# The delta rule's output product in three float32r passes, with other queue and ScalarE orders

## The chip, the cores and the metric

One Trainium2 chip, eight cores, one launch. Each core has TensorE (matmuls, called PE in the profile, its weight loads PEld), VectorE (DVE), ScalarE (ACT), GpSimd (POOL) and SyncE (SP), which here only issues transfers. The metric is the device time of the slowest core in microseconds (us); lower is better.

## What is computed

Two transformer layers, each attention and then a feed-forward part, with a layer norm before and behind each. The change touches the first attention, a gated delta rule over B = 2 sequences of T = 1024 tokens, width 256, 16 heads of 128, and the order of two stretches behind it. Cut to what matters:

```python
qkv = silu(causal_conv(x @ W_qkv, conv_w)); q, k, v = split(qkv)     # 4 taps
a, bb, gate = split(x @ W_ab); beta = 2 * sigmoid(bb); g = -exp(A_log) * softplus(a + dt_bias)
q = l2norm(q) / sqrt(128); k = l2norm(k)
for t in range(T):                                                   # per head, S is 128x128
    S = S * exp(g_t); delta = (v_t - k_t @ S) * beta_t
    S = S + outer(k_t, delta); o_t = q_t @ S
o = o * silu(gate)
o = o * rsqrt(mean(o * o) + 1e-5) * o_norm_w
out = o.reshape(B, T, 2048) @ W_o                                    # the output product
x = x + layernorm(out)
x = x + layernorm(ffn(layernorm(x)))      # int32 weights, zero point 128, scales per row
# then a layer of rotary causal attention (16 heads of 16) and a mixture of 16 experts
```

## The kernel before

Four cores work on each sequence; each computes the delta rule over all its tokens and owns a quarter of them at the end. Tokens go in NC = 8 chunks of P = 128, heads in NQ = 4 quartets of U = 4, so there are SLOTS = 32 pairs of a quartet and a chunk. The loop `for s in STEADY` (s = -1 to 28) is a software pipeline in which slot s works on several of them: it projects and convolves pieces for later ones (`project`, `first_tap`, `tap`), prepares the keys, norms and decays of chunk s + 1 (FRONT), inverts the 16x16 diagonal blocks of chunk s on GpSimd (`base_case`), solves the triangular system of chunk s - 1 by levels 4, 5 and 6 (`multiply_at`, `mask_level`, `multiply_tx`, `copy_level`), and applies the state and makes the output of chunk s - 2 (BACK). The slots behind it are written out one by one; DRAIN is 29, s = 33 the last.

The order on each engine is written out by hand, and each engine runs its queue in that order. What an operation needs of another engine it waits for on a semaphore. A `Stage` counts one semaphore over the slots: `x.after(s)` is its value when slot s is done, `x.before(s)` that of the slot before. So an instruction that has to wait also holds all behind it on its engine.

The way of the output in a slot: VectorE makes Z = O * gate (`gate_o`), ScalarE sums its squares (`square_z`), GpSimd makes the factors (`out_factors`), ScalarE scales (`scale_z`, L863), TensorE transposes (`turn_z`, L1433), ScalarE copies the transposed tile with the norm's weight (`copy_zt`, L869, to ZT), and TensorE multiplies by W_o (`output`, L1441: four float32 products of 128x128 by 128x256, one a head, summed in PSUM bank 7). A float32 product shows as two records. VectorE adds the bank to the sum (`add_out`, L1108), and only then may the next slot's keys be turned in that bank. The pieces are convolved by turns in banks 0 and 1: TensorE projects piece i (`project`, L1329, six float32r products: two halves of the width in three passes of high and low parts of weights and rows), ScalarE writes its first tap (`first_tap`, L797), VectorE adds three (L1064), and the bank is free.

The float32r operands are split: ScalarE writes the rounded copy (`lead_of_piece`, `lead_of_gate`), GpSimd the difference (`split_piece`, `split_gate`). The weights of a quartet are reloaded by SyncE once in eight slots: `load_kinds` (nine transfers) and `load_gate` for the next quartet, `load_out` at slot 8 q + 2. Behind slot 29 the first layer's feed-forward part begins between the last slots: `ff.make` casts the int32 weights to float32r (two pieces each for gate, up and down), `ff.n1` merges the delta rule's output into X, which SyncE reloads since its place held the keys of four chunks, in two blocks of four tiles (`dve_merge` waits for `x_again`), norms it and turns it.

`ffn_to_heads` runs the feed-forward part, then projects queries and keys in six items: `rotate(x)` on VectorE, then three bf16 parts of the sum: `cast_hi` (ScalarE), `take_rest` (VectorE), `cast_mid` (ScalarE), `take_lo` (VectorE), and `copy_parts` (ScalarE) puts further copies of them side by side. SyncE moves them to the heads' rows when `copied` and `lo_taken` say so. `n2.act_lay(act, 1)` lays the last four normed tiles, which items 2 to 5 read.

## Time and profile before

| | |
|---|---|
| median of 3 runs | 1061.63 us (1061.49 to 1063.48) |
| the profiled execution's own time | 1061.7 us |
| its span, slowest core (core 5) | 1059.8 us; the cores 1051.8 to 1059.8 |
| busy: PE, PEld, DVE, ACT, POOL | 922.9, 760.7, 686.6, 670.6, 504.5 us |
| mean granted clock of TensorE, core 5 | 0.942 |
| L1441, the output product | 256 records, 63.6 us |
| L869 to L1441, TensorE waiting for ZT | 7.3 us |

The span goes from the first to the last instruction of one profiled execution. Times in the rows are microseconds from the span's start. A busy TensorE is not one at its peak, since matmuls are pipelined and their ends are modelled: what a group of them costs is the time from its start to the start of the next. The granted clock is 1.00 at 2.4 GHz and 0.50 at 1.2 GHz.

### The profile page before, as it was taken

How to read it: one execution, taken by the hardware profiler on the slowest of the kernel's cores; microseconds unless marked ns; L12 is line 12 of the kernel's file. 1: busy time of each engine (PE TensorE's matmuls, PEld its weight loads, DVE VectorE, ACT ScalarE, POOL GpSimd, SP SyncE). 2: the span in 40 equal slices, each digit the busy share in tenths (PEclk: the TensorE clock that was granted, in tenths of full speed). 3: DMA queues.
4: the chain of work that ended last, by engine and by line, in shares of the span. 5: the costliest groups of instructions: out<-in, count | busy, mean ns of one | idle time of the engine just before them, and what ended most of it. 6: DMA issues, size and time to landing. Idle time of an engine off the chain costs nothing. (4 is left out here: it accounts for less than half of the span.)

```text
span 1059.8 us, 27812 instructions; the slowest of 8 cores (1051.8 to 1059.8 us)
## 1 busy us (share of the span) xinstructions
PE 922.9 (87%) x10036; PEld 760.7 (72%) x10036; DVE 686.6 (65%) x1799; ACT 670.6 (63%) x2005; POOL 504.5 (48%) x1410
## 2 busy tenths in 40 slices
PE   2787999999999999989899999998859896698697
PEld 2576877888887788878778888886747663344586
DVE  4766667677676777766777677763433745786444
ACT  2565787877878877786877778776634432565111
POOL 3545567754765765574575667557502431000100
PEclk9877999999999999999999999998978998799699
DMA  6202221112242122141212113122220203360600
GB/s 172 62 12 48 56 55 36 35 46 45 57 108 56 35 48 57 36 113 38 54 46 49 45 36 121 45 70 56 51 76 23 79 1 59 72 168 1 179 1 11
DMA packets 142704, 62.46 MB, mean 59 GB/s; under 512 B 62183, under 2 KB 137511, under 8 KB 142568
## 3 DMA queue, kind: packets, MB, share of 16 engines
q1 hardware_dynamic: 140120, 59.09, 22.0%
q10 hardware_dynamic: 2448, 1.60, 0.7%
q8 instruction: 81, 1.33, 0.5%
q14 instruction: 55, 0.45, 0.2%
HBM read 45.29 MB, written 11.27 MB: 53 GB/s over the span
## 5 line engine op out<-in xcount | busy, mean ns | idle before, releaser
L1064 DVE SCALAR_TENSOR_TENSOR dr_conv<-PS,dr_cw,dr_conv 128x256 f32<-128x256 f32 x576 | 276.7, 481 | 75.2 <-ACT dr_conv L797 64.5
L1329 PE MATMUL PS<-dr_Xh,dr_Wp 128*128 128x260 f32 x768 | 194.6, 315 | 10.1 <-DVE dr_conv L1064 9.9
L1329 PEld LDWEIGHTS PS<-dr_Xh,dr_Wp 128*128 128x128 f32 x768 | 138.7, 199 | 15.7 <-issue 11.0
L797 ACT ACTIVATE dr_conv<-PS,dr_cw 128x256 f32<-128x256 f32 x192 | 91.7, 477 | 72.7 <-PE PS L1329 69.4
L627 POOL TENSOR_TENSOR dr_Db<-dr_Db,dr_Dm 32x14 f32<-32x14 f32 (+6 forms) x448 | 114.3, 255 | 35.1
L623 POOL TENSOR_TENSOR dr_Dm<-dr_Db 32x14 f32<-32x14 f32 (+6 forms) x448 | 112.3, 251 | 30.2
L1329 PE MATMUL PS<-dr_Xl,dr_Wp 128*128 128x260 f32 x384 | 112.5, 293 | 0.0
L611 POOL TENSOR_TENSOR dr_Qsq<-dr_QK 128x512 f32<-128x512 f32 x32 | 33.3, 1039 | 158.7 <-ACT dr_QK L808 153.4
L217 POOL TENSOR_TENSOR n_rstd<-n_rstd,half 128x4 f32<-128x4 f32 (+1 forms) x6 | 5.8, 975 | 179.0 <-DVE n_rstd L162 179.0
L1329 PEld LDWEIGHTS PS<-dr_Xl,dr_Wp 128*128 128x128 f32 x384 | 76.6, 199 | 0.1
L1441 PE MATMUL PS<-ff_W,dr_ZT 128*128 128x256 f32 x256 | 63.6, 391 | 7.3 <-ACT dr_ZT L869 7.3
L1346 PE MATMUL PS<-dr_S,dr_QK 128*128 128x128 f32 x512 | 67.0, 287 | 0.4 <-DVE dr_S L1090 0.4
L1397 PE MATMUL PS<-dr_QK 128*128 128x256 f32 x256 | 66.6, 405 | 0.0
L1346 PEld LDWEIGHTS PS<-dr_S,dr_QK 128*128 128x128 f32 x512 | 64.4, 204 | 0.7 <-issue 0.6
L1083 DVE TENSOR_TENSOR dr_Yw<-PS,dr_w 128x512 f32<-128x512 f32 x31 | 21.4, 692 | 60.9 <-ACT dr_RHS_Y L850 60.9
L1441 PEld LDWEIGHTS PS<-ff_W,dr_ZT 128*128 128x128 f32 x256 | 46.1, 189 | 16.2 <-ACT dr_ZT L869 11.0
L644 POOL TENSOR_TENSOR dr_rs<-dr_ss,half 128x4 f32<-128x4 f32 x32 | 43.1, 1347 | 29.5 <-DVE dr_ss L1116 29.5
L1130 DVE SCALAR_TENSOR_TENSOR dr_AM<-PS,dr_negc,dr_Ex 128x256 f32<-128x256 f32 x128 | 52.9, 476 | 4.3 <-PE PS L1397 2.5
L1397 PEld LDWEIGHTS PS<-dr_QK 128*128 128x128 f32 x256 | 48.6, 200 | 7.0
L888 ACT ACTIVATE dr_Xm<-PS 64x128 f32<-64x128 f32 x64 | 16.0, 271 | 57.8 <-PE PS L1499 57.8
L1346 PE MATMUL PS<-dr_RHS_Y,dr_Xm 128*128 128x128 f32 x256 | 38.2, 294 | 15.8 <-DVE dr_RHS_Y L1077 12.1
L1146 DVE COPY dr_W<-PS 128x64 f32<-128x64 f32 x64 | 11.7, 220 | 56.0 <-PE PS L1468 55.9
(291 smaller groups left out, 2454.8 us busy)
## 6 DMA issues: line engine op xcount, KB each, us to landing
dr_am<-dr_AM SPq DMA_DIRECT2D x32, 256.0 KB, 2.3
dr_Tm<-dr_t SPq DMA_DIRECT2D x32, 256.0 KB, 3.0
dr_Xm<-dr_x SPq DMA_DIRECT2D x32, 256.0 KB, 3.4
ff_W<-in_L_W_qkv SPq DMA_DIRECT2D x18, 256.0 KB, 6.3
he_ks<-he_KX SPq DMA_DIRECT2D x32, 96.0 KB, 2.6
ex_W_rest<-in_w SPq DMA_DIRECT2D x12, 256.0 KB, 5.7
ff_W<-in_L_W_ab SPq DMA_DIRECT2D x8, 256.0 KB, 4.2
ff_W<-in_L_W_o SPq DMA_DIRECT2D x4, 512.0 KB, 7.6
```

Source lines behind the costliest of these rows:

```text
L611: nc.gpsimd.tensor_tensor(Qsq[:], QK[:, ring(s + 1), 1], QK[:, ring(s + 1), 1], ALU.mult).then_inc(q_squared.sem, 1)
L623: nc.gpsimd.tensor_tensor(prod, D[:, 0:k, k:k + 1].broadcast_to([P // BLK * U, k, n]), D[:, k:k + 1, k + 1:].broadcast_to([P // BLK * U, k ...
L627: nc.gpsimd.tensor_tensor(D[:, 0:k, k + 1:], D[:, 0:k, k + 1:], prod, ALU.add).then_inc(base_steps.sem, 1)
L644: nc.gpsimd.tensor_tensor(rs[:], ss[:], half_u, ALU.pow).then_inc(rs_ready.sem, 1)
L797: nc.scalar.activation(conv[:, pair % 2, kind, u, :], bank[g % 2][:, 1:1 + 2 * P], ACT.Copy, scale=cw[:, pair // (NC // 2) % 2, kind, u, 0 ...
L1064: nc.vector.scalar_tensor_tensor(out, src[:, 1 + j:1 + j + 2 * P], cw[:, pair // (NC // 2) % 2, kind, u, j:j + 1], out, ALU.mult, ALU.add) ...
L1083: nc.vector.tensor_tensor(Yw[:], per_unit(bank[5]), over_columns(w[:, ring(s - 2)]), ALU.mult).then_inc(yw_ready.sem, 1)
L1130: nc.vector.scalar_tensor_tensor(AM[:, ring(s + 1), u, :, :], bank[5 + u // 2][:, o:o + 2 * P].rearrange("p (a n) -> p a n", a=2), negc[:, ...
L1329: last = nc.tensor.matmul(bank[g % 2][:, 0:n], w[:, k, kind, u * DK:(u + 1) * DK], x[:, k, at:at + n], start=(i == 0), stop=(i == 3 * KD - 1))
L1346: last = nc.tensor.matmul(dst[:, u * P:(u + 1) * P], lhs(u), rhs(u), start=True, stop=True)
L1397: last = nc.tensor.matmul(bank[5 + u // 2][:, (u % 2) * 2 * P:(u % 2 + 1) * 2 * P] .rearrange("p (a n) -> p a n", a=2), QK[:, ring(s + 1), ...
L1441: last = nc.tensor.matmul(bank[7][:, 0:D], ZT[:, u, :], Wo[:, u, :], start=(u == 0), stop=(u == U - 1))
```

## The change

The output product takes three passes of float32r, like the projections: W_o is split into Woh (ScalarE, `lead_of_out`) and Wol (GpSimd, in the place of Wo), in slots 2, 10, 18 and 26; z is split into ZTh, which `copy_zt` writes, and ZTl, which a new VectorE operation `zt_rest` takes from the bank. `output` waits for both and does twelve products. For room Qsq and Ex share a tile, Vt shares one with ZTl and Yw one with ZTh, and `squares`, `v_to_silu` and `weigh_y` wait for the other use. `multiply_tx(s, 6)` goes behind the slot's last piece and its `copy_level(s, 6)` to the next slot. On ScalarE `first_tap(s, 3)` goes behind `copy_level(s, 5)` and `copy_zt(s)`, and `copy_y(s)` ahead of `first_tap(s, 0)`. Behind the loop SyncE issues the loads of the down weights and of X's first block ahead of the last inverse, ScalarE makes two pieces of weights a slot, not three, and the rest further on, and TensorE waits for four of them ahead of `ff.up(pe, 0)` and for six ahead of `ff.down(pe, 0)`. In the items ScalarE and VectorE work in another order, and `n2.act_lay(act, 1)` stands right behind `copy_parts(0)`. In the written-out slots `zt_rest` stands ahead of `mask_level(d + 1, 4)`, behind `mask_level(s, 4)` of the next two, and ahead of `gate_o` or `add_out` in the last.

```diff
+        Woh, Wol = sb("Woh", [P, U, D], F32R), tools.at(ffn.base + 4 * 4 * FI, "dr_Wol", [P, U, D], F32R)
...
+        at_vt = tools.fence("dr_Vt_ZTl", 2 * KB, ctx)
+        Vt, ZTl = tools.at(at_vt, "dr_Vt", [P, U, P]), tools.at(at_vt, "dr_ZTl", [P, U, P], F32R)
+        Qsq = Ex = sb("Qsq_Ex", [P, U, P])
...
+        at_yw = tools.fence("dr_Yw_ZTh", 2 * KB, ctx)
+        Yw, ZTh = tools.at(at_yw, "dr_Yw", [P, U, P]), tools.at(at_yw, "dr_ZTh", [P, U, P], F32R)
...
+        out_splits = {q * NC + 2: q for q in range(NQ)}
...
+                        if s == DRAIN + 2:
+                            sp.wait_ge(qk_silu.sem, qk_silu.after(FRONT[1]))
+                            sp.wait_ge(v_silu.sem, v_silu.after(FRONT[1]))
+                            ffn.load(sp, 4)
+                            ffn.load(sp, 5)
+                            rows_again(0)
                         inverse_to_memory(s)
                         inverse_from_memory(s)
...
-                ffn.load(sp, 4)
-                ffn.load(sp, 5)
-                for n, cs in enumerate(NORM_BLOCKS):
-                    sp.wait_ge(su_ready.sem, su_ready.after(BACK[1] - 2 + n))
-                    sp.dma_start(X[:, cs[0]:cs[-1] + 1, :], A_input.rearrange("(c p) d -> p c d", p=P)[:, cs[0]:cs[-1] + 1, :]).then_inc(x_again[n], 16)
+                rows_again(1)
...
+                    pool.wait_ge(am_ready.sem, am_ready.before(s))
+                    pool.wait_ge(w_ready.sem, w_ready.before(s))
...
+                    if s in out_splits:
+                        pool.wait_ge(wo_hi, out_splits[s] + 1)
+                        nc.gpsimd.tensor_tensor(Wol[:], Wo, Woh[:], ALU.subtract).then_inc(wo_split, 1)
...
+                    act.wait_ge(out_ready.sem, out_ready.before(min(s, DRAIN)))
                     nc.scalar.activation(Vt[:], conv[:, pair % 2, 2, :, cols], ACT.Silu).then_inc(v_silu.sem, 1)
...
+                    nc.scalar.activation(ZTh[:], per_unit(bank[7]), ACT.Copy, scale=onorm[:, 0:1]).then_inc(zt_copied.sem, 1)
+
+                def lead_of_out(q):
+                    act.wait_ge(Wo_in, 16 * (q + 1))
+                    nc.scalar.activation(Woh[:], Wo, ACT.Copy).then_inc(wo_hi, 1)
...
                     first_tap(s - 1, PIECES - 1)
+                    if has(SOLVE, s - 1):
+                        copy_level(s - 1, 6)
                     if front:
                         qk_to_silu(s)
                     if back:
                         scale_qs(s)
                     for i in splits(s - 1)[3:]:
                         lead_of_piece(i)
-                    first_tap(s, 0)
                     if back:
                         copy_y(s)
+                    first_tap(s, 0)
                     if front:
                         copy_k(s)
                     if s in gate_splits:
@@ -980,22 +999,23 @@
                         copy_level(s, 4)
                     if front:
                         exp_decays(s)
+                    if s in out_splits:
+                        lead_of_out(out_splits[s])
                     first_tap(s, 2)
                     for i in splits(s)[:3]:
                         lead_of_piece(i)
                     if back:
                         scale_z(s)
-                    first_tap(s, 3)
                     if solve:
                         copy_level(s, 5)
                     if back:
                         copy_zt(s)
+                    first_tap(s, 3)
                     first_tap(s, 4)
-                    if solve:
-                        copy_level(s, 6)
...
-                    ff.make(act, 3 * (s - d - 2))
+                    ff.make(act, 2 * (s - d - 2))
                     copy_level(s, 5)
-                    ff.make(act, 3 * (s - d - 2) + 1)
+                    ff.make(act, 2 * (s - d - 2) + 1)
                     square_z(s)
-                    ff.make(act, 3 * (s - d - 2) + 2)
                     copy_level(s, 6)
                 ff.n1.act_lay(act, 0)
                 scale_qs(d + 4)
+                ff.make(act, 4)
                 copy_y(d + 4)
                 scale_z(d + 3)
                 copy_zt(d + 3)
                 gate_to_silu(d + 4)
+                ff.make(act, 5)
...
                 def weigh_y(s):
                     dve.wait_ge(y_copied.sem, y_copied.after(s))
                     dve.wait_ge(w_ready.sem, w_ready.after(s - 3))
+                    dve.wait_ge(out_ready.sem, out_ready.before(s) if s <= DRAIN + 1 else out_ready.after(s - 2))
                     nc.vector.tensor_tensor(Yw[:], per_unit(bank[5]), over_columns(w[:, ring(s - 2)]), ALU.mult).then_inc(yw_ready.sem, 1)
...
+                def zt_rest(s):
+                    dve.wait_ge(zt_copied.sem, zt_copied.after(s))
+                    nc.vector.scalar_tensor_tensor(ZTl[:], per_unit(bank[7]), onorm[:, 0:1], ZTh[:], ALU.mult, ALU.subtract).then_inc(zt_split.sem, 1)
...
                     convolve(s, 3)
+                    if back:
+                        zt_rest(s)
                     if solve:
                         mask_level(s, 6)
                     tap(s, 4, 1)
...
                 def output(s):
                     q = (s - 2) // NC
-                    pe.wait_ge(zt_copied.sem, zt_copied.after(s))
-                    pe.wait_ge(Wo_in, 16 * (q + 1))
-                    for u in range(U):
-                        last = nc.tensor.matmul(bank[7][:, 0:D], ZT[:, u, :], Wo[:, u, :], start=(u == 0), stop=(u == U - 1))
+                    pe.wait_ge(zt_split.sem, zt_split.after(s))
+                    pe.wait_ge(wo_split, q + 1)
+                    for i, (u, w, z) in enumerate([(u, w, z) for w, z in ((Woh, ZTh), (Wol, ZTh), (Woh, ZTl)) for u in range(U)]):
+                        last = nc.tensor.matmul(bank[7][:, 0:D], z[:, u, :], w[:, u, :], start=(i == 0), stop=(i == 3 * U - 1))
                     last.then_inc(out_ready.sem, 1)
...
                         multiply_at(s, 6)
                     if back:
                         output(s)
+                    project(s, PIECES - 1)
                     if solve:
                         multiply_tx(s, 6)
-                    project(s, PIECES - 1)
 
...
                 cast_hi(0)
                 cast_mid(0)
+                copy_parts(0)
+                n2.act_lay(act, 1)
                 cast_hi(1)
                 cast_mid(1)
-                copy_parts(0)
                 copy_parts(1)
-                n2.act_lay(act, 1)
-                for x in range(2, len(ITEMS)):
+                cast_hi(2)
+                cast_mid(2)
+                for x in range(3, len(ITEMS)):
                     cast_hi(x)
-                    if x > 2:
-                        cast_mid(x - 1)
-                    if x > 3:
-                        copy_parts(x - 2)
-                cast_mid(len(ITEMS) - 1)
-                copy_parts(len(ITEMS) - 2)
+                    copy_parts(x - 1)
+                    cast_mid(x)
                 copy_parts(len(ITEMS) - 1)
...
                 take_rest(1)
                 take_lo(1)
-                for x in range(2, len(ITEMS)):
+                rotate(2)
+                take_rest(2)
+                for x in range(3, len(ITEMS)):
                     rotate(x)
-                    if x > 2:
-                        take_lo(x - 1)
+                    take_lo(x - 1)
                     take_rest(x)
```

## Rows read from the trace of the kernel before

**Rows 1.** TensorE's stretches (width, busy, granted clock, DMA), and its wait near 794.

```profile
415.04:436.91 21.87, 21.23 (x276) 1.00 0.18 43
459.07:485.77 26.70, 22.60 (x276) 0.94 0.48 124
...
794.10:800.90 6.80, 5.18 (x25) 0.50 0.00 1
...
795.72 1.08 PE L237 MATMUL PS<-consts,n_first 128*128 128x128 f32 x4 [2.62 <-DVE fq_XTl L260]
```

**Rows 2.** TensorE in slot 16, in order of time: start, length, line, operation.

```profile
434.24 0.63 PE L1433 MATMUL PS<-consts,dr_OZ 128*128 128x128 f32 x4
...
436.19 0.44 PE L1471 MATMUL PS<-dr_Tm,dr_AM 64*64 64x64 f32 x4 [0.23 <-ACT dr_Xm L885]
436.91 1.99 PE L1441 MATMUL PS<-ff_W,dr_ZT 128*128 128x256 f32 x8 [0.27 <-ACT dr_ZT L869]
438.83 0.68 PE L1499 MATMUL PS<-dr_Xm,dr_W 64*64 64x64 f32 x8
439.44 0.39 PE L1329 MATMUL PS<-dr_Xh,dr_Wp 128*128 128x260 f32 x1
...
440.26 1.95 PE L1346 MATMUL PS<-dr_S,dr_QK 128*128 128x128 f32 x16
...
442.64 0.28 PE L1329 MATMUL PS<-dr_Xh,dr_Wp 128*128 128x260 f32 x1
443.06 1.16 PE L1346 MATMUL PS<-dr_RHS_Y,dr_Xm 128*128 128x128 f32 x8
```

**Rows 3.** ScalarE in the same slot.

```profile
432.81 1.29 ACT L863 ACTIVATE dr_OZ<-dr_OZ,dr_f 128x128 f32<-128x128 f32 x4
...
434.78 0.21 ACT L883 ACTIVATE dr_Tm<-PS 32x64 f32<-32x64 f32 x1
...
436.17 0.69 ACT L869 ACTIVATE dr_ZT<-PS,dr_onorm 128x512 f32<-128x512 f32 x1
436.75 0.47 ACT L797 ACTIVATE dr_conv<-PS,dr_cw 128x256 f32<-128x256 f32 x1
```

**Rows 4.** VectorE in the same slot: the three taps of the fourth piece.

```profile
435.98 1.51 DVE L1064 SCALAR_TENSOR_TENSOR dr_conv<-PS,dr_cw,dr_conv 128x256 f32<-128x256 f32 x3
```

**Rows 5.** Slot 10: W_o's load, its landing, the exponentials; and the gate's copy (slot 17).

```profile
294.25 0.76 SPq L368 DMA_DIRECT2D ff_W<-in_L_W_o  x1
...
DMA to landing us min/median/max: 7.0/7.0/7.0
...
297.18 1.14 ACT L823 ACTIVATE dr_Ex<-PS,dr_vecF 128x128 f32<-128x128 f32 x4
...
446.57 1.05 ACT L905 ACTIVATE dr_Wgh<-ff_W 128x1024 fp32r<-128x1024 f32 x1
```

**Rows 6.** Slots 31 and 32: SyncE, then VectorE, then TensorE.

```profile
764.66 1.59 SPq L605 DMA_DIRECT2D X<-in_x  x1
...
755.63 1.12 DVE L1090 SCALAR_TENSOR_TENSOR dr_S<-dr_S,dr_vecB,PS 128x128 f32<-128x128 f32 x4 [1.25 <-PE PS L1346]
...
773.62 1.67 DVE L173 SCALAR_TENSOR_TENSOR X<-Yt,n_rstd,X 128x256 f32<-128x256 f32 x4 [10.32 <-DMA X<-in_x]
...
778.30 2.08 PE L1346 MATMUL PS<-dr_RHS_Y,dr_Xm 128*128 128x128 f32 x8 [10.96 <-DVE dr_RHS_Y L1077]
```

**Rows 7.** The items and attention's start: VectorE, then TensorE, then SyncE.

```profile
893.83 0.48 DVE L2090 SCALAR_TENSOR_TENSOR fq_QF<-PS,at_bq,ff_W 128x256 f32<-128x256 f32 x1 [7.56 <-PE PS L1981]
...
897.27 0.75 DVE L2090 SCALAR_TENSOR_TENSOR fq_QF<-PS,at_bq,ff_W 128x512 f32<-128x512 f32 x1 [1.19 <-PE PS L1981]
...
888.89 1.09 PE L237 MATMUL PS<-consts,n_late 128*128 128x128 f32 x4 [7.59 <-ACT ff_W L252]
...
913.84 0.91 PE L2242 MATMUL PS<-he_ks,he_qs 100*128 100x512 bf16 x2 [7.96 <-DMA he_ks<-he_KX]
...
909.21 0.57 SPq L1888 DMA_DIRECT2D he_qs<-he_QX  x1
```

More of the change, by code:

```diff
@@ L94, in sb, with fence @@
         return (ctx or self.ctx).enter_context(self.nc.sbuf_tensor(name, shape, dt))
-    def fence(self, name, size):
+    def fence(self, name, size, ctx=None):
         base = self.nc.sbuf_base
-        self.sb(name, [P, size // 4])
+        self.sb(name, [P, size // 4], F32, ctx)
         return base
@@ L340, in delta_rule @@
         Wg_in, wg_hi, wg_split = sem("Wg_in"), sem("wg_hi"), sem("wg_split")
-        Wo_in = sem("Wo_in")
+        Wo_in, wo_hi, wo_split = sem("Wo_in"), sem("wo_hi"), sem("wo_split")
         wab_hi, wab_split = sem("wab_hi"), sem("wab_split")
@@ L396, in delta_rule @@
         conv = common.conv
-        Vt = sb("Vt", [P, U, P])
-        Qsq = sb("Qsq", [P, U, P])
+        at_vt = tools.fence("dr_Vt_ZTl", 2 * KB, ctx)
+        Vt, ZTl = tools.at(at_vt, "dr_Vt", [P, U, P]), tools.at(at_vt, "dr_ZTl", [P, U, P], F32R)
+        Qsq = Ex = sb("Qsq_Ex", [P, U, P])
         ssk = sb("ssk", [P, U])
@@ L405, in delta_rule @@
         negc = sb("negc", [P, U])
-        Ex = sb("Ex", [P, U, P])
         Db2 = sb("Db", [P // BLK * U, 2, BLK, BLK])
@@ L410, in delta_rule @@
         Dm = sb("Dm", [P // BLK * U, BLK * BLK // 4])
-        Yw = sb("Yw", [P, U, P])
+        at_yw = tools.fence("dr_Yw_ZTh", 2 * KB, ctx)
+        Yw, ZTh = tools.at(at_yw, "dr_Yw", [P, U, P]), tools.at(at_yw, "dr_ZTh", [P, U, P], F32R)
         ssz = sb("ssz", [P, U])
@@ L415, in delta_rule @@
         f = sb("f", [P, U])
-        ZT = sb("ZT", [P, U, P])
         half_u = half[:, 0:1].broadcast_to([P, U])
@@ L510, in delta_rule @@
         zt_copied = stage("zt_copied", 1, BACK)
+        zt_split = stage("zt_split", 1, BACK)
         out_ready = stage("out_ready", 1, BACK)
@@ L552, in inverse_from_memory, with rows_again @@
                     sp.dma_start(Xm[:, s % (RING - 1)], whole(A_x)).then_inc(x_in.sem, 16)
+                def rows_again(n):
+                    cs = NORM_BLOCKS[n]
+                    sp.wait_ge(su_ready.sem, su_ready.after(BACK[1] - 2 + n))
+                    sp.dma_start(X[:, cs[0]:cs[-1] + 1, :], A_input.rearrange("(c p) d -> p c d", p=P)[:, cs[0]:cs[-1] + 1, :]).then_inc(x_again[n], 16)
                 for n, cs in enumerate(FIRST_BLOCKS):
@@ L597, in on_sync @@
                             ffn.load(sp, 3)
-                sp.wait_ge(qk_silu.sem, qk_silu.after(FRONT[1]))
-                sp.wait_ge(v_silu.sem, v_silu.after(FRONT[1]))
-                ffn.load(sp, 4)
-                ffn.load(sp, 5)
-                for n, cs in enumerate(NORM_BLOCKS):
-                    sp.wait_ge(su_ready.sem, su_ready.after(BACK[1] - 2 + n))
-                    sp.dma_start(X[:, cs[0]:cs[-1] + 1, :], A_input.rearrange("(c p) d -> p c d", p=P)[:, cs[0]:cs[-1] + 1, :]).then_inc(x_again[n], 16)
+                rows_again(1)
             def on_pool(pool):
@@ L992, in on_act @@
                         copy_zt(s)
+                    first_tap(s, 3)
                     first_tap(s, 4)
-                    if solve:
-                        copy_level(s, 6)
                 d = DRAIN
                 first_tap(d - 1, PIECES - 1)
+                copy_level(d - 1, 6)
                 qk_to_silu(d)
@@ L1272, in on_dve @@
                 make_am(d + 1)
+                zt_rest(d)
                 mask_level(d + 1, 4)
@@ L1289, in on_dve @@
                 mask_level(s, 4)
+                zt_rest(s - 1)
                 gate_o(s)
@@ L1301, in on_dve @@
                 mask_level(s, 4)
+                zt_rest(s - 1)
                 gate_o(s)
@@ L1310, in on_dve @@
                 sum_o(d + 4)
+                zt_rest(d + 3)
                 gate_o(d + 4)
@@ L1314, in on_dve @@
                 ff.gated(dve, 1)
+                zt_rest(d + 4)
                 add_out(d + 4)
@@ L1646, in on_pe @@
                 pe.wait_ge(*ff.n1.is_laid(4))
-                pe.wait_ge(ffn.made, 6)
+                pe.wait_ge(ffn.made, 4)
                 ff.up(pe, 0)
@@ L1654, in on_pe @@
                 pe.wait_ge(gate_silu.sem, gate_silu.after(d + 4))
+                pe.wait_ge(ffn.made, 6)
                 ff.down(pe, 0)
@@ L1666, in __init__ @@
         self.A = A_gate, A_gs, A_up, A_us, A_down, A_dsc
+        self.base = tools.nc.sbuf_base
         self.W = tools.sb("ff_W", [P, self.PIECES, FI], F32)
```

1 line of the change is left out of this document (removed).

## The prediction, made before the changed kernel ran

> **What bounds the kernel now.** I read the page first, then one slot of the loop on each engine in order of time, then the waits, then the places where TensorE stands still for longest.
>
> The delta rule's loop runs from about 100 to 760 us of the span, and all but the first slots hold the same work. From one output product to the next there are 21.87 us, TensorE is busy for 21.23 of them, and its granted clock is 1.00, the 2.4 GHz level [rows 1]. So in this loop each microsecond that TensorE waits is a microsecond of the kernel, unless a later wait shrinks for it. The reader is to see in the slot's rows how close the other engines follow. The transposes of z (`turn_z`) start at 434.24. ScalarE has ended `scale_z` at 432.81 + 1.29 = 434.10. The output product starts at 436.91 after a wait for the copied ZT, and the two halves of `multiply_at(s, 6)` already had 0.23 between them [rows 2, 3]. The way is a ring: TensorE up to `project(s, 1)`, ScalarE from `first_tap(s, 1)` to `scale_z`, `turn_z`, ScalarE again, the output product, and TensorE on to the next slot. Anything put between `turn_z` and the output product lengthens every slot.
>
> After the loop TensorE stands still at three places that matter here. In slot 32 it waits 10.96 us for the right sides. VectorE has them queued behind the merge of the first normalization block, and that waited for the reload of X, issued at 764.66, 9 us after the last reader of its place was done (VectorE takes its result at 755.63) [rows 6]. Behind the feed-forward layer VectorE starts on item 2 at 893.83, since TensorE waited 7.59 us, to 888.89, until ScalarE laid the first two of the last four normed tiles, and TensorE starts attention at 913.84 after 7.96 us for the first heads' keys, issued from 909.21 [rows 7].
>
> **The change in the loop: what it adds.** `output(s)` now waits for `zt_split`, thus for `zt_rest(s)` on VectorE, and this stands behind all three taps of `convolve(s, 3)`. Their first tap, `first_tap(s, 3)`, has moved on ScalarE behind `copy_level(s, 5)` and `copy_zt(s)`. Step by step from the end of `scale_z` at 434.10: level 5's six copies take 436.17 - 434.78 = 1.39 and end at 435.5 (their products were done before, so nothing holds them); `copy_zt` holds ScalarE for 436.75 - 436.17 = 0.58, to 436.1, and the transposes end at 434.24 + 0.63, in time; `first_tap(s, 3)` takes 0.47, to 436.6 [rows 2, 3]. VectorE had its three taps at 435.98, for 1.51; they now end at 438.1 [rows 4]. `zt_rest` is a scalar_tensor_tensor over 128x512 with an operand in PSUM. The loop has none; the nearest, at 897.27, took 0.75 [rows 7], and it can hardly be under the 0.69 of the ScalarE copy over the same tile [rows 3], so 0.7 to 0.8, taken 0.75. With 0.05 for a semaphore the product starts at 438.9, which is 4.6 after `turn_z` in place of 2.67: 1.9 more. TensorE has work for at most 436.91 - 0.27 - 0.23 - 434.24 = 2.2 of it, so it now stands still for about 2.5 in one piece. If nothing holds the taps behind `copy_zt`, the growth is 1.4; if mask or merge work on VectorE comes between too, 2.3.
>
> **What it takes away.** The four float32 products take 438.83 - 436.91 = 1.92 [rows 2]. They are 16 passes of 256 columns, so 0.12 a pass. Twelve passes of float32r lie between 12 x 256 / 2.4 GHz = 1.28 and 12 x (440.26 - 439.44) / 6 = 1.64, by the sixth piece, whose six products of 260 columns include one start [rows 2]; next to that piece the two share the start, so I take 1.4, 0.5 saved. `multiply_tx(s, 6)` now stands between the sixth piece and `meet_state`, so VectorE finishes piece 5's first taps before the state's products are ready, and the wait of `solve_y` goes: the last product of the piece ahead of it starts at 442.64 and `solve_y` at 443.06, 0.42 apart where 0.2 would do [rows 2]. That is 0.2. `copy_y` ahead of a tap is worth nothing where TensorE has the gate's products to do. Sum per slot: 1.9 - 0.5 - 0.2 = +1.2, in 27 slots (s = 2 to 28) +32.4.
>
> The three waits added for shared tiles (`squares`, `v_to_silu`, `weigh_y`) are met slots ahead or half a slot ahead, and cost nothing; GpSimd, which `squares` holds, is idle there in any case.
>
> **The split of Wo.** `lead_of_out` puts a 128x1024 copy on ScalarE ahead of `scale_z` in four slots; the gate's copy of that shape took 1.05 [rows 5]. ScalarE is on the ring there, so about 0.85 each, 3.4. It also waits for Wo. In slot 10 SyncE issued that load at 294.25, behind the nine loads of the next piece weights, and it landed 7.0 later, at 301.3; ScalarE is through the exponentials at 297.18 + 1.14 = 298.3 [rows 5]. The added wait before the product of the slot before gives 1.9 - 0.7 = 1.2 of this 3.0 back, so 1.8 are left, in slots 10 and 18 (slot 26 has shorter loads ahead): 3.6. Behind `lead_of_out` stand `first_tap(s, 2)`, the taps and `scale_z`, that is, TensorE. Together +7. The bounds are 3 (Wo in time) and 12 (full wait three times). GpSimd's difference ends while TensorE waits for ZT.
>
> **After the loop.** The reload of rows 0 to 3 is queued ahead of `inverse_to_memory(31)` and waits only for `su_ready` of slot 31, met at 755.6. The two loads of the down weights are issued before, so nothing rides along. Issued at 755.6 and with the 9.0 it took (773.62 - 764.66) it lands at 764.6; alone it may take half. VectorE is free for the merge at 763.3. So the chain that starts at 773.62 starts at 763.3 to 764.6 [rows 6]: 9 to 10.3 less. TensorE's products behind it ran at half clock (eight in 2.08 against 1.16 [rows 2, 6]), some 2 more. I take -12. The makes moved out of slot 32 give 1 ahead of `act_lay` and cost 1 after `scale_qs`: 0. `zt_rest` in the last five slots is paid by the shorter products: 0.
>
> For the heads, ScalarE lays the last tiles right after `copy_parts(0)`. The first two transposes wait for it from 888.89 - 7.59 = 881.3; two tiles take about 1.2, and from there the way to item 2 is the present one, 893.83 - 888.89 = 4.9, unless VectorE is still at item 1: 887.4 to 888, 5.8 less. Then each of the last three items saves VectorE about 0.8 of standing behind ScalarE's cast of the item after it, 2.4 in all, and the four loads for the first heads, issued from 909.21 and 4.6 ahead of attention's start, no longer end last but ScalarE's copies do, which gives 1.3 more [rows 7]. -9.5, between -5.8 (the items alone) and -11.
>
> **The clock.** A stand of 2.5 us in every slot is new. In the slot from 459.07 to 485.77 TensorE stood still for 26.70 - 22.60 = 4.1 us, not 0.64, and the mean clock is 0.94: its busy time was 22.60 against 21.23 for the same work [rows 1], so a fall costs 1.4. Another follows a wait of 2.62 that ended at 795.72: from 794.1 to 800.9 the granted clock is 0.50 [rows 1]. So I expect falls in the majority of slots, two of three: 18 x 1.4 = +25; the bounds are 0 and 27 x 1.4 = 38. The Trainium skill says so of loops in general (TensorE: Matmul & The Clock Gate, HAM oscillation): a loop in which TensorE waits once per pass may lose the full clock in each pass. By that rule the time would be at the upper bound, 1118; the trace shows such a fall after a single wait of this length, not yet in a loop.
>
> **Sum.** The profiled execution took 1061.7, of which 1059.8 are span; the median of the runs is 1061.63, the same. 1061.7 + 32.4 + 7 - 12 - 9.5 = 1079.6, and with the falls 1104.6: 1105 us.
>
> **Rivals.**
> - The clock holds: 1080. For it: the fall in slot 18 followed a wait longer than 2.5, and the products after the wait are dense. Against it: the fall after 2.62.
> - The wait hardly grows: then the product saves 0.5 and VectorE's wait 0.2 in 27 slots, and 1061.7 - 19 + 7 - 21.5 = 1028 plus 27 times the growth. It decides at a growth of 1.2 us per slot: under it the kernel is faster. For it: ScalarE and VectorE have idle time in each slot. Against it: the order of both queues, in which every step named has its instruction ahead of it. At a growth of 0.6 it gives 1045.
> - It is worse: the clock falls in every slot, or one of the gains after the loop is lost to another wait, such as the right sides held by the stream of loads: 1118 to 1128.
>
> **How the numbers follow.** Falls in most slots 0.48, with an own range of 1092 to 1117; the clock holds 0.27; worse 0.14; the wait hardly grows 0.11. The range 1070 to 1122 leaves out the case of the wait that hardly grows and half of the worse one, 0.18. A time within 0.2% of before, about what a measurement of this kernel can tell from no change, would need a growth right at 1.2: faster 0.09, same 0.02, slower 0.89.
>
> **What would show it.** From one output product to the next 23.1 us at full clock and about 24.5 with a fall, against 21.87; TensorE's wait before the product put down to the new VectorE instruction, near 2.5; twelve products in 1.4; a granted clock under 1.00 in the loop; ScalarE waiting 2 us for Wo in slots 10 and 18; the wait of 10.96 for the right sides gone; attention 9.5 earlier relative to the end of the feed-forward layer. I am wrong if the three taps do not stand between `copy_zt` and the product in time, or if the float32r passes take much over 0.12 each.

## The result, and the profile after

The changed kernel takes 1133.58 us (median of 4, 1131.06 to 1135.7) against 1062.56 (median of 4, 1061.49 to 1065.39): a ratio of 1.066, 95% interval 1.063 to 1.070. The forecast was 1105 with a range of 1070 to 1122, so the side was right and the size was not. The profiled execution took 1135.7, with a span of 1133.5 on core 5, 73.7 more than the span of before. Medians below leave out executions in which the cores of a die had a lowered clock, and in four runs (float32 behind rest, the tap ahead, the early reload, the heads' order) some cores had it even so, so these are read by their other cores.

The page of the changed kernel, its head and its clock in 40 slices, then the clock of the kernel before:

```profile
span 1133.5 us, 28143 instructions; the slowest of 8 cores (1112.1 to 1133.5 us)
PE 962.8 (85%) x10164; PEld 820.9 (72%) x10164; DVE 714.6 (63%) x1831; ACT 674.8 (60%) x2009; POOL 513.6 (45%) x1414
PEclk8788998888979888899998889988879899789899
L1474 PE MATMUL PS<-dr_Woh,dr_ZTh 128*128 128x256 f32 x128 | 30.7, 375 | 69.9 <-DVE dr_ZTl L1129 67.1
...
PEclk9877999999999999999999999998978998799699
```

The rows of clock digits say it first: 8 in much of the loop, where it was 9 almost throughout. The fourth line has TensorE waiting 67.1 us in all for the new tile. The output product in slot 14, in the order of time (TensorE, then ScalarE, then VectorE; start, length, line, operation), answers to [rows 2 to 4]:

```profile
433.35 0.63 PE L1466 MATMUL PS<-consts,dr_OZ 128*128 128x128 f32 x4
...
434.64 0.68 PE L1504 MATMUL PS<-dr_Tm,dr_AM 64*64 64x64 f32 x8
437.93 1.22 PE L1474 MATMUL PS<-dr_Woh,dr_ZTh 128*128 128x256 f32 x4 [2.62 <-DVE dr_ZTl L1129]
438.95 1.05 PE L1474 MATMUL PS<-dr_Wol,dr_ZTh 128*128 128x256 f32 x4
...
434.61 0.69 ACT L882 ACTIVATE dr_ZTh<-PS,dr_onorm 128x512 fp32r<-128x512 f32 x1
435.20 0.83 ACT L809 ACTIVATE dr_conv<-PS,dr_cw 128x256 f32<-128x256 f32 x2
...
435.70 1.52 DVE L1085 SCALAR_TENSOR_TENSOR dr_conv<-PS,dr_cw,dr_conv 128x256 f32<-128x256 f32 x3 [0.52 <-ACT dr_conv L809]
437.14 0.74 DVE L1129 SCALAR_TENSOR_TENSOR dr_ZTl<-PS,dr_onorm,dr_ZTh 128x512 fp32r<-128x512 f32 x1
```

The reader is to see the chain as forecast: copy of ZTh, first tap, three taps, `zt_rest`, product, 437.93 - 433.35 = 4.6 behind `turn_z`. `zt_rest` takes 0.74, and TensorE stands still for 2.62. What follows is the part that was mis-sized. These are stretches of TensorE on core 5 (width, busy of PE, PEld, DVE, ACT, POOL, then granted clock, DMA share, GB/s): the slot that begins with that product, a stand later in the loop, then two falls of the clock.

```profile
437.93:465.09 27.16, 24.54 (x279) 22.31 (x279) 16.82 (x45) 17.18 (x54) 12.90 (x40) 0.81 0.15 34
514.68:517.30 2.62, 0.00 (x0) 0.00 (x0) 2.13 (x5) 0.72 (x2) 2.62 (x4) 1.00 0.34 103
409.90:420.10 10.20, 9.22 (x45) 8.87 (x46) 5.70 (x15) 3.56 (x6) 4.95 (x8) 0.50 0.30 65
437.20:447.40 10.20, 9.47 (x46) 9.12 (x47) 5.45 (x15) 3.80 (x7) 1.36 (x3) 0.50 0.30 61
```

A slot is 27.16 us where it was 21.87 [rows 1]; a whole stand (the second row) can be at full clock, and the two falls shown begin near the end of one, 1.0 and 0.7 us ahead of the products at 410.9 and 437.9, and last 10.2 us each. In the kernel before the fall of slot 18 lasted 3.4 us (476.7 to 480.1). The rest answers to [rows 5 to 7]: ScalarE's wait for Wo in slot 10, the reload of X and the right sides of slot 32, the start of attention.

```profile
324.87 1.06 ACT L886 ACTIVATE dr_Woh<-ff_W 128x1024 fp32r<-128x1024 f32 x1 [2.85 <-DMA ff_W<-in_L_W_o]
...
855.41 0.37 SPq L560 DMA_DIRECT2D X<-in_x  x1
...
863.09 1.67 DVE L173 SCALAR_TENSOR_TENSOR X<-Yt,n_rstd,X 128x256 f32<-128x256 f32 x4
...
867.77 1.16 PE L1379 MATMUL PS<-dr_RHS_Y,dr_Xm 128*128 128x128 f32 x8 [0.81 <-DVE dr_RHS_Y L1098]
...
988.39 0.91 PE L2276 MATMUL PS<-he_ks,he_qs 100*128 100x512 bf16 x2 [3.72 <-PEq L2757]
```

VectorE now starts the merge of X without a wait, TensorE's wait for the right sides is 0.81 in place of 10.96, and the one ahead of attention 3.72 in place of 7.96.

**Where the 73.7 us are.** Between the starts of output products, before against after, both core 5:

| stretch | before | after | difference |
| --- | --- | --- | --- |
| to slot 2 | 124.4 | 124.6 | +0.3 |
| slot 2 to 28 | 583.4 | 675.1 | +91.7 |
| 28 to 29 | 30.7 | 36.0 | +5.3 |
| 29 to 33 | 75.7 | 65.4 | -10.4 |
| 33 to attention | 99.7 | 87.3 | -12.4 |
| attention on | 146.0 | 145.1 | -0.8 |

One core is no exact measure of the short stretches. Over the eight cores 28 to 29 took 30.7 to 33.1 before and 35.8 to 36.0 after, 29 to 33 took 72.6 to 76.1 and 65.3 to 65.4, and 33 to attention 98.6 to 99.7 and 87.2 to 87.9.

### The profile page after: what moved, and what is told of

Same layout as the page of the kernel before. It is cut to its first block and busy times, and to the rows that moved or that the text cites. A ratio compares the mean times of both kernels' runs of the same rounds, so it can differ in the third digit from the quotient of the medians.

```text
span 1133.5 us, 28143 instructions; the slowest of 8 cores (1112.1 to 1133.5 us)
## 1 busy us (share of the span) xinstructions
PE 962.8 (85%) x10164; PEld 820.9 (72%) x10164; DVE 714.6 (63%) x1831; ACT 674.8 (60%) x2009; POOL 513.6 (45%) x1414
## 5 line engine op out<-in xcount | busy, mean ns | idle before, releaser
L809 ACT ACTIVATE dr_conv<-PS,dr_cw 128x256 f32<-128x256 f32 x192 | 88.1, 474 | 183.3 <-PE PS L1362 182.0
L1362 PEld LDWEIGHTS PS<-dr_Xh,dr_Wp 128*128 128x128 f32 x768 | 152.6, 219 | 18.0 <-issue 15.2
L620 POOL TENSOR_TENSOR dr_Qsq_Ex<-dr_QK 128x512 f32<-128x512 f32 x32 | 33.3, 1039 | 223.5 <-ACT dr_QK L820 223.3
L1379 PE MATMUL PS<-dr_S,dr_QK 128*128 128x128 f32 x512 | 98.0, 369 | 0.4 <-DVE dr_S L1112 0.4
L1379 PEld LDWEIGHTS PS<-dr_S,dr_QK 128*128 128x128 f32 x512 | 90.2, 273 | 3.4 <-issue 0.6
L1474 PE MATMUL PS<-dr_Woh,dr_ZTh 128*128 128x256 f32 x128 | 30.7, 375 | 69.9 <-DVE dr_ZTl L1129 67.1
L1474 PEld LDWEIGHTS PS<-dr_Woh,dr_ZTh 128*128 128x128 f32 x128 | 23.0, 250 | 74.0 <-DVE dr_ZTl L1129 73.8
L1430 PE MATMUL PS<-dr_QK 128*128 128x256 f32 x256 | 65.4, 399 | 0.0
L1105 DVE TENSOR_TENSOR dr_Yw<-PS,dr_w 128x512 f32<-128x512 f32 x31 | 21.5, 692 | 68.2 <-ACT dr_RHS_Y L863 68.1
L1156 DVE SCALAR_TENSOR_TENSOR dr_AM<-PS,dr_negc,dr_Qsq_Ex 128x256 f32<-128x256 f32 x128 | 52.9, 476 | 4.7 <-PE PS L1430 2.9
L1098 DVE SCALAR_TENSOR_TENSOR dr_RHS_Y<-PS,dr_vecB,dr_Vn 128x128 f32<-128x128 f32 x128 | 36.0, 344 | 29.7 <-PE PS L1379 29.7
L856 ACT ACTIVATE ff_W<-PS,dr_vecB 128x128 f32<-128x128 f32 x128 | 36.2, 365 | 24.8 <-PE PS L1379 24.8
L1112 DVE SCALAR_TENSOR_TENSOR dr_S<-dr_S,dr_vecB,PS 128x128 f32<-128x128 f32 x124 | 34.8, 343 | 18.4 <-PE PS L1379 18.4
```

What stands on the lines that cost most here:

```text
L809: nc.scalar.activation(conv[:, pair % 2, kind, u, :], bank[g % 2][:, 1:1 + 2 * P], ACT.Copy, scale=cw[:, pair // (NC // 2) % 2, kind, u, 0 ...
L856: last = nc.scalar.activation(QSg[:, u, :], bank[6][:, u * P:(u + 1) * P], ACT.Copy, scale=vecB[:, s - 2, 1, u:u + 1])
L1098: nc.vector.scalar_tensor_tensor(RHS[:, u, :], bank[5][:, u * P:(u + 1) * P], vecB[:, s - 2, 0, u:u + 1], Vn[:, ring(s - 2), u, :], ALU.mu ...
L1156: nc.vector.scalar_tensor_tensor(AM[:, ring(s + 1), u, :, :], bank[5 + u // 2][:, o:o + 2 * P].rearrange("p (a n) -> p a n", a=2), negc[:, ...
L1362: last = nc.tensor.matmul(bank[g % 2][:, 0:n], w[:, k, kind, u * DK:(u + 1) * DK], x[:, k, at:at + n], start=(i == 0), stop=(i == 3 * KD - 1))
L1379: last = nc.tensor.matmul(dst[:, u * P:(u + 1) * P], lhs(u), rhs(u), start=True, stop=True)
```

## Experiments

Sixteen runs, all timed against the kernel before on the same chip. "Half" is the time at half clock from slot 3 to slot 28, mean of the eight cores of the profiled execution; "falls" are those that begin in the same 25 slots, counted over the eight cores, in brackets those of 10 us and more; "stand" is TensorE's wait ahead of the product in a plain slot; "slot" is one at full clock.

| kernel | us | ratio (95%) | stand | slot | falls | half |
| --- | --- | --- | --- | --- | --- | --- |
| changed | 1133.6 | 1.066 (1.063-1.070) | 2.62 | 22.9 | 139 (65) | 125 |
| wait filled | 1080.5 | 1.015 (1.010-1.021) | 0.43 | 22.9 | 5 (0) | 4 |
| third filled | 1094.6 | 1.031 (1.027-1.034) | 1.75 | 22.9 | 84 (0) | 45 |
| rest after two taps | 1096.2 | 1.030 (1.025-1.034) | 2.10 | 22.4 | 123 (4) | 60 |
| rest after one tap | 1090.2 | 1.027 (1.021-1.032) | 1.58 | 21.9 | 130 (15) | 75 |
| rest first | 1049.7 | 0.985 (0.981-0.989) | 0.83 | 21.3 | 18 (7) | 18 |
| orders alone | 1020.5 | 0.959 (0.954-0.963) | 0 | 21.0 | 5 (0) | 4 |
| float32 behind rest | (1121.7) | 1.048 (1.039-1.057) | 2.62 | 23.2 | 137 (0) | 70 |
| two behind product | 1126.7 | 1.060 (1.057-1.063) | 2.62 | 23.4 | 160 (0) | 87 |
| two before keys | 1140.7 | 1.074 (1.070-1.078) | 2.63 | 23.3 | 128 (50) | 125 |
| two mid-slot | 1123.4 | 1.055 (1.051-1.059) | 2.36 | 22.9 | 121 (38) | 91 |
| two before turn_z | 1107.5 | 1.046 (1.030-1.061) | 2.15 | 22.9 | 110 (0) | 56 |

**Is the loss clock or wait?** Nine products that compute nothing of use go ahead of the output product.

```
         if back:
+            pe.wait_ge(am_ready.sem, am_ready.after(s))
+            for i in range(9):
+                nc.tensor.matmul(bank[6][:, 0:P], ident[:], ident[:], start=True, stop=True)
             output(s)
```

> The changed kernel with nine products of 128x128 float32 that compute nothing of use, put on TensorE ahead of the output product of each slot of the loop; they take some 2.1 of the 2.62 us in which it stood still, and nothing becomes earlier or later by them. Theory A (most of the loss is clock, some 4 us a fall): no or few falls in the loop, 23.3 to 23.8 us a slot, 1065 to 1080 us. Theory B (the slots of 27 us are long through waits, and the lower clock only goes with them): 1120 or more. If a fall costs the 1.4 us predicted: about 1105.

TensorE, and then the slot behind it, in that run (core 5):

```profile
434.95 2.27 PE L1620 MATMUL PS<-consts 128*128 128x128 f32 x18
437.65 0.74 PE L1474 MATMUL PS<-dr_Woh,dr_ZTh 128*128 128x256 f32 x4 [0.43 <-DVE dr_ZTl L1129]
...
437.66:460.57 22.91, 22.49 (x297) 20.27 (x298) 16.82 (x45) 16.87 (x54) 12.90 (x40) 1.00 0.17 41
```

With 243 more products the kernel is 53 us faster, at the 1080 that the rival "the clock holds" gave; with falls at 1.4 us each, as forecast, filling the stand would have left about 1105. Slots 2 to 28 take 610.7 to 611.7 us on the four cores without a fall, against 578.6 to 579.5 on those of the kernel before: +32 for the longer wait, the cheaper product and the split of Wo together. In the changed kernel the same stretch takes 654.4 to 675.1: the clock's share is 43 to 64. Theory A holds.

**How the length of the stand acts.** One run puts three useless products in place of nine, so that the stand shrinks and the product stays as late; two put `zt_rest(s)` ahead of the last tap, or of the last two taps, of piece 3.

```
-    convolve(s, 3)
-    if back:
-        zt_rest(s)
+    tap(s, 3, 1)
+    tap(s, 3, 2)          # or behind zt_rest
+    if back:
+        zt_rest(s)
+    tap(s, 3, 3)
```

> As the filled wait, but with three products in place of nine: TensorE still stands for about 1.9 of the 2.62 us, and the output product starts as late as in the changed kernel. If the length of a fall hangs on the time that TensorE stands in one piece, the falls should now be like those of the run with two taps ahead (3.4 us long and 1.5 us dear, in place of 10.2 long and 4.1 dear), although the product is no earlier: 1095 to 1112 us. If it is the lateness of the product, not the stand, that makes the slots long: 1125 or more. If the last 0.7 us of the stand were all of it: 1080 to 1090.

> The changed kernel with zt_rest(s) ahead of the last of the three taps of piece 3: the wait before the product falls from 2.62 to about 2.15 us. If the clock follows the length of the wait gradually: fewer falls, 1085 to 1110 us. If any wait over some 1.5 us in each slot brings it down as before: 1133 less 27 x 0.48 = 1120. If the falls stop at this length: 1050 to 1070.

> The changed kernel with zt_rest(s) behind the first of the three taps of piece 3: TensorE stands for about 1.6 us before the product. With the full clock a slot is 22.4 - 0.5 = 21.9 us. If the clock now holds in the loop: 1060 to 1068 us (0.5 us a slot over the kernel with zt_rest first, which took 1049.7). If falls of 3.4 us still come in most slots: 1090 or more.

Two slots of the kernel with two taps ahead, one at full clock and one with a fall (core 1):

```profile
201.36:223.75 22.39, 20.30 (x279) 18.19 (x279) 16.72 (x45) 16.86 (x54) 16.18 (x45) 1.00 0.17 42
415.91:439.74 23.83, 21.73 (x279) 19.63 (x279) 16.73 (x45) 16.87 (x54) 12.91 (x40) 0.93 0.16 40
```

A fall there is 3.4 us long and makes the slot 1.4 longer: the price in the prediction. Falls are nearly as frequent there as in the changed kernel (123 and 130 against 139). A third of the wait filled takes 39 us off, though no product is earlier by it. That the clock would hold at a stand of 1.6 was wrong (1090.2, expected 1060 to 1068). The 1096.2 with two taps ahead lies in the range of the gradual theory (1085 to 1110), but not by its cause, fewer falls: at 1.6 to 2.1 most falls stay and are mostly short, and the time at half clock doesn't shrink evenly with the stand (125, 60, 75); only with 0.83 do they all but end.

**The place of zt_rest.** `zt_rest(s)` ahead of `convolve(s, 3)`, nothing else changed (the rows are of core 2):

> The changed kernel with zt_rest(s) ahead of convolve(s, 3) on VectorE. Theory A: the wait before the output product shrinks by the three taps, from 2.62 to about 1.1, the clock falls seldom or never, the slot is 21.5 to 22.3 us: 1035 to 1055 us. Theory B (the three passes and the split, not the place of zt_rest, cost the time): over 1090. Theory C (the wait moves to the sixth piece, whose bank the three taps now free later, and the clock falls all the same): 1070 to 1090.

```profile
439.94 0.74 PE L1474 MATMUL PS<-dr_Woh,dr_ZTh 128*128 128x256 f32 x4 [0.83 <-DVE dr_ZTl L1129]
440.52 0.62 PE L1474 MATMUL PS<-dr_Wol,dr_ZTh 128*128 128x256 f32 x4
440.97 0.63 PE L1474 MATMUL PS<-dr_Woh,dr_ZTl 128*128 128x256 f32 x4
441.47 0.36 PE L1362 MATMUL PS<-dr_Xh,dr_Wp 128*128 128x260 f32 x1
```

84 us less than the changed kernel, by two lines of VectorE's order; theory A. Here the twelve passes take 441.47 - 439.94 = 1.53 at full clock, 0.13 each, 0.4 less than the 1.92 of the float32 product before.

**The orders without the float32r product.** `copy_zt` writes a float32 tile, `output(s)` waits for `zt_copied` and makes the four products of before, and `zt_rest`, `lead_of_out` and the difference of Wo go.

> The changed kernel with its queue, ScalarE and attention orders, but the output product in float32 from one ZT, as before; no zt_rest, no split of Wo. Theory A (the wait of 2.62 us for zt_rest, and the falls of the clock that it brings, are the whole loss): the loop keeps 21.7 to 21.9 us a slot, the gains after the loop stay (21 to 28), so 1033 to 1042 us. Theory B (the new orders themselves lengthen the slot, by first_tap(s, 3) behind copy_zt): 22.5 us or more a slot, 1055 or more.

Its slot (core 0), and the product without a wait:

```profile
403.68:424.72 21.04, 20.81 (x274) 18.26 (x275) 15.89 (x43) 16.94 (x55) 12.92 (x41) 1.00 0.19 45
...
424.00 0.68 PE L1499 MATMUL PS<-dr_Tm,dr_AM 64*64 64x64 f32 x8
424.72 1.13 PE L1469 MATMUL PS<-ff_W,dr_ZTh 128*128 128x256 f32 x4
```

1020.5 us, better than both kernels and 12 under the lowest expected: the orders also shorten the slot by 0.84. The orders are worth 41 us and more, and the float32r product as it was placed costs 113. To see which order shortens the slot, `first_tap(s, 3)` was put back ahead of `copy_level(s, 5)`:

> The kernel with the new orders and the product in float32 (1020.5 us), with first_tap(s, 3) back on ScalarE ahead of copy_level(s, 5) and copy_zt(s). Theory A (that move is what shortens the slot, since multiply_at(s, 6) and the output product then wait for nothing): 21.7 us a slot in place of 21.03, 27 x 0.67 = 18 more: 1036 to 1041. Rival (the gain is from the order of TensorE and of VectorE's taps): 1020 to 1026.

```profile
425.35 0.44 PE L1499 MATMUL PS<-dr_Tm,dr_AM 64*64 64x64 f32 x4 [0.23 <-ACT dr_Xm L899]
426.06 1.13 PE L1469 MATMUL PS<-ff_W,dr_ZTh 128*128 128x256 f32 x4 [0.27 <-ACT dr_ZTh L879]
```

Slots are 21.29 long (core 5), with the waits of 0.23 and 0.27 of [rows 2] back. So that move is worth 0.26 of the 0.84, not 0.67, and neither theory holds by itself, as the 1029.9 us of the run say too; how the other 0.58 divides among TensorE's order, `copy_level(s - 1, 6)` and `copy_y` was not tried.

**Wo.** On the kernel with `zt_rest` first, the load of Wo goes ahead of the nine loads:

```
     if c == 1 and 1 <= q < NQ:
+        sp.wait_ge(out_ready.sem, out_ready.after(s))
+        load_out(sp, q)
         sp.wait_ge(w_split, 3 * U * (q + 1))
```

> The kernel with zt_rest(s) ahead of convolve(s, 3), and the load of Wo for the next quarter issued ahead of the nine loads of the piece weights, some 5 us earlier. Theory A (slots 10, 11, 26 and 27 are 7 us longer twice since ScalarE waits 2.7 us for Wo and the clock falls behind it): 14 us less than the 1049.7 without it, 1033 to 1040. Theory B (the copy and GpSimd's difference of Wo, not the load, cost the time): 1045 or more.

1046.0 (0.984, 0.981 to 0.987): by its ratio no clear gain on the 0.985 without it, and not the 14 us of theory A, so theory B. The product of slot 10 waits all the same (as do the other three behind a split of Wo, 11.1 us in all on core 0), now for GpSimd's difference, which stands behind the small steps of the triangular blocks:

```profile
302.98 2.33 POOL L758 TENSOR_TENSOR dr_Wol<-ff_W,dr_Woh 128x1024 fp32r<-128x1024 f32 x1
...
305.46 0.72 PE L1472 MATMUL PS<-dr_Woh,dr_ZTh 128*128 128x256 f32 x4 [2.79 <-POOL dr_Wol L758]
```

**Can float32r pay in this loop?** On top of that, the product goes to bank 4, and its first eight passes don't wait for `zt_rest`; the mask and `multiply_tx(s, 6)` move too:

> As the kernel with the early Wo, but the output product goes to the bank of the gate (bank 4), its eight passes with ZTh start when ScalarE has copied, and only the four with ZTl wait for zt_rest; mask_level(s, 6) goes ahead of convolve(s, 3), and multiply_tx(s, 6) ahead of the sixth piece. If float32r can pay at all in this loop, it is here: the stand of 0.8 us before the product goes, 0.3 to 0.5 comes ahead of the sixth piece: 20.8 to 21.0 us a slot, 1020 to 1030 us, against 1020.5 with the product in float32. If the sixth piece waits for the late taps instead: 21.3 or more, 1035 or more.

```profile
422.43 0.71 PE L1481 MATMUL PS<-dr_Woh,dr_ZTh 128*128 128x256 f32 x4
...
425.35 0.36 PE L1360 MATMUL PS<-dr_Xh,dr_Wp 128*128 128x260 f32 x1 [0.66 <-DVE dr_conv L1083]
```

1053.8 (0.992, 0.989 to 0.994). The product starts at once, but the sixth piece then waits 0.66 for the taps that come behind `zt_rest` and the mask, and a slot is 21.58. VectorE's 0.7 for `zt_rest` has no idle place there. Of the places tried for it none beats float32 in 1.92 to 2.0 us; that none can is not shown.

**Why the falls last three times as long.** With the stand of 2.62 kept, the product is made in float32 again (it still waits for `zt_rest`, and Wo isn't split):

> The changed kernel with zt_rest(s) and its place kept, but the output product in float32 from ZTh and the unsplit Wo, still held until zt_rest is done: the stand of 2.62 us without the float32r passes. Theory A (the stand alone brings the clock down): falls of some 10 us in most slots as in the changed kernel, slots of 27 us, 1125 to 1145 us less 7 for the split of Wo: 1118 to 1138. Rival (the short float32r passes behind the stand are what keep the clock low for so long): falls of 3.4 us at 1.5 each or none, 1075 to 1105.

The 1121.7 lies in theory A's range, but by cores 2, 3, 6 and 7, which lose 15 to 17 us behind the start of attention (161 in place of 144 to 146); the others end at 1102 to 1107. The loop is alike on all eight, 648.2 to 652.3 from slot 2 to 28 against 654.4 to 675.1: 16 to 18 falls a core, as in the changed kernel, and none of 10 us. So the rival holds in kind. Two slots of core 0 and a fall:

```profile
250.58:273.78 23.20, 20.42 (x275) 18.28 (x276) 16.82 (x45) 16.85 (x54) 12.90 (x40) 0.99 0.16 40
399.96:424.64 24.68, 21.90 (x274) 19.34 (x275) 16.82 (x45) 16.85 (x54) 15.64 (x45) 0.94 0.15 38
399.60:403.00 3.40, 3.04 (x7) 2.48 (x8) 1.78 (x5) 0.00 (x0) 3.10 (x5) 0.50 0.28 29
```

A fall costs 24.68 - 23.20 = 1.5. So the stand alone does not set the loss; but the slot at full clock was longer too, 23.2 against 22.9. Four runs add two products of 128x128 float32 (0.42 us, nothing of use) to the changed kernel, at four places: behind the output product; ahead of `multiply_kq`; ahead of the transposes in `turn_z`; ahead of those in `turn_k`.

> The changed kernel with two products of 128x128 float32 (some 0.42 us, nothing of use) right behind the output product; the stand of 2.62 us and the float32r passes stay. Theory L (what TensorE does just behind the stand decides how soon the full clock is back: short float32r passes hold it off): falls become 3.4 us long for the most part, the time at half clock in the loop goes from 106 to 157 us a core to 60 to 85, and the whole from 1133.6 to 1110 to 1125 though each slot holds 0.42 us more. Theory P (the length of the slot at full clock, 22.9 against 23.2 and more, decides it): the same here.

> The same two products, but in the middle of the slot, ahead of multiply_kq(s), some 13 us behind the stand. Theory L: nothing gained, 106 us or more at half clock in the loop, 1140 to 1147 us. Theory P (the length of the slot): the same as with the two behind the product, 1110 to 1125 us.

> The changed kernel with the same two products right ahead of the transposes of z, on the ring, so that the slot at full clock becomes 23.3 us as with the two behind the product, and the stand of 2.62 us and the float32r passes right behind it stay as they are. Theory L (what TensorE does just behind the stand decides): falls of 10.2 us as in the changed kernel, three or more on most cores, 1135 to 1150 us. Theory P (the length of the slot): no falls of 10.2 us, as in the run with the two behind, 1120 to 1130 us.

> The changed kernel with the same two products ahead of the transposes of the keys, some 9 us behind the output product, where TensorE has no stand that they could fill: the slot at full clock should become 23.3 us and the stand stay at 2.62. Theory L (work right behind the stand decides how long a fall lasts): falls of 10.2 us as in the changed kernel, 1135 to 1150 us. Theory P (the length of the slot): none of 10.2, 1120 to 1130 us.

The middle two (1123.4, which is in the range of theory P, and 1107.5, below both) left the slot at 22.9 and took from the stand (2.36 and 2.15), so they don't part the theories. The first and the last do part them: both have a stand of 2.62 and a slot of 23.3 to 23.4. Two behind the product, then two before the keys (core 5 of each; a slot or a fall a row):

```profile
410.53:433.89 23.36, 20.73 (x284) 18.63 (x284) 16.82 (x45) 16.86 (x54) 15.66 (x44) 0.99 0.16 40
460.60:464.00 3.40, 3.40 (x18) 3.40 (x18) 1.67 (x4) 0.00 (x0) 0.00 (x0) 0.50 0.33 33
433.30:440.10 6.80, 6.21 (x31) 5.87 (x31) 3.37 (x9) 0.79 (x3) 0.00 (x0) 0.50 0.43 91
```

```profile
418.39:441.71 23.32, 20.69 (x284) 18.65 (x284) 16.82 (x45) 16.87 (x54) 15.62 (x44) 0.99 0.17 40
441.71:469.38 27.67, 25.03 (x283) 22.84 (x283) 16.81 (x45) 17.20 (x54) 12.88 (x40) 0.81 0.15 34
441.10:451.30 10.20, 9.59 (x46) 9.24 (x47) 5.33 (x14) 3.93 (x8) 1.41 (x4) 0.50 0.30 61
```

No fall of 10 us in 160 with the two right behind the product, 50 in 128 with the same two 9 us later. The traces show more than the counts, for how long a fall lasts goes with where it begins. In the changed kernel all 63 falls of 10.2 us begin 0.6 to 1.1 us ahead of the product, and of the 26 that begin over 1.0 us behind it 20 last 6.8. With the two before the keys it is the same (49 falls of 10.2 so far ahead; 65 of 67 so far behind last 6.8). With the two right behind the product 43 falls that begin as far ahead last 6.8, none 10.2, and all 22 that begin as far behind last 3.4. So what TensorE does just behind the stand decides how long the half clock lasts, not the length of the slot; what sets where in a slot a fall begins stays open, and with it how many there are of each kind. The whole gains little by it (6.9 us, to 1126.7, where theory L said 1110 to 1125), since there are more falls.

**The gains behind the loop, each alone on the kernel before.**

> The kernel before with the early reload of X alone. As predicted: 12 us less, 1048 to 1051. Rival (the loads of the down weights, now issued earlier, or the right sides, take part of it back): 1053 to 1058.

> The kernel before with the new order of the feed-forward and attention items on ScalarE and VectorE alone. As predicted: 9.5 us less (5.8 to 11), 1051 to 1056; the whole changed kernel shows 12.3 less at this place, which would give 1049.

The reload: slots 29 to 33 take 62.8 to 64.2 us over the eight cores in place of 72.6 to 76.1, 11 less in the mean; the median, 1059.0 (0.993, 0.987 to 0.999), is set by cores 2 and 3 (1059.3 in the trace, where the other six take 1041.5 to 1049.7) and doesn't carry the size. The heads: 1051.4 (0.983, 0.976 to 0.990), and the way from slot 33 to attention is 86.2 to 88.1 in place of 98.6 to 99.7, as in the whole change.

## Why the prediction was off: the price of a fall

- **The chain ahead of the product: right.** 4.6 behind `turn_z`, stand 2.62 (forecast 2.5), `zt_rest` 0.74 (0.75), put down to VectorE. The passes take 0.13 each at full clock, 1.53 in all (1.4), so they save 0.4 and not 0.5. (The forecast's own steps to 438.9 add up to a growth of 2.0, of which it took 1.9; measured 1.9.) At full clock the slot is 22.9, +1.04 (forecast 23.1, +1.2).
- **Wo: too high.** With the wait filled and no fall, a plain slot is 1.0 longer than before, and the ways to the products of slots 10, 18 and 26 are 1.9 to 2.3 longer: 0.9 to 1.3 for each of three copies, 3.1 in all; the forecast had 7 for four. The load was late in slot 10 almost alone (2.85 on core 5, nothing on core 0 of the filled run). GpSimd's difference ended about when ZT was ready: in one to four of the four places it was what the product waited for, 2.8 in place of 2.62. That cost little because the stand was so long; with `zt_rest` first and the early load all four products waited 2.8 for it. Chain and Wo together: +32 (27 for 26 plain slots, 3.1, and 2 spread over other slots), forecast 39.
- **The clock: the step that failed.** "So a fall costs 1.4", "18 x 1.4 = +25". The number was right, 16 to 19 falls a core, but the prediction gives no working for "two of three", so that is a good guess. The cost was taken from the fall in slot 18 of before, which lasted 3.4 us. Each microsecond at half clock costs 0.41 in both kernels (1.4 / 3.4; 64 / 157 on core 5; 43 / 106 on core 0). The slowest core of the changed kernel spends 157 us at half clock in the loop, 8.7 a fall, and pays 64, 3.6 a fall, in place of 25. The upper bound of 38 came from the number of slots, with the length of a fall held fixed; it was no bound. The sign stood in the prediction's own rows: the fall that followed a wait of 2.62 lasted 6.8 us (794.1 to 800.9 [rows 1]), twice the one priced, and at 0.41 for each microsecond 18 of those make +50, so 1130. The way from slot 28 to 29, +5.3, holds falls of 10.2 and 6.8 us where before had two of 3.4, and no term stood for that.
- **Behind the loop: the sum right, by luck in part.** -10.4 for the reload (-12; -9 in the mean of the cores), -12.4 for the heads (-9.5, and past its own bound of -11): -22.8, forecast -21.5. Two errors of opposite sign cancel; which step of the heads gave more than forecast was not looked for.
- **The sum.** Forecast 32.4 + 7 + 25 - 21.5 = 42.9. Measured 32 + 64 - 4 (slot 18 of before had a fall and a stand of 3.3 of its own) + 5.3 - 22.8 - 0.5 = 74.
- **The rivals.** "The clock holds", 1080, is the kernel with the filled wait to 0.5 us; in the changed kernel it did not hold. "The wait hardly grows": not as the change was made, but nearly so with `zt_rest` first. There the product starts 2.78 behind `turn_z` (437.16 to 439.94), a growth of 0.1, and the slot is 0.56 shorter; the kernel takes 1049.7, faster than before as the rival says, though its sum gives 1031 (products that wait 2.8 for GpSimd's difference and the 18 falls were not in it). "It is worse", 1118 to 1128, comes nearest by the time, but for neither of its reasons: falls came in two of three slots, and both gains came.

The Trainium skill (TensorE: Matmul & The Clock Gate, HAM oscillation) tells of a kernel in which every tile starts cold behind a wait that is longer than the tile's work. Here the wait is 2.62 us in a slot of 23 to 27, and 139 falls in 8 x 25 slots, two of three, agree with it in kind, not in every slot.

## What to carry to other kernels

A wait added in each pass of a dense loop was paid twice here, once as a wait and once as clock, and the second was the larger (43 to 64 us against 32). Price the clock as time at half speed, from the length of a fall in a loop like the one to come, not as so much for each fall; and take for the upper bound that it may last a good part of the slot (10 of 27 us here). An operation that makes TensorE's work cheaper but puts another engine's between two of its steps (0.4 saved, 0.74 added here) has to have a place where that engine is idle, or it isn't worth it.
